# Gather of the senders ahead of the second filter layer, on TensorE, in the first edge stage of a fused graph network

**Trace summary.** The page is one execution under the profiler, slowest core; times in us unless marked ns, Lnnn a source line. Parts: engine busy times, 40 slices in busy tenths (PEclk is TensorE's granted clock), DMA queues, the critical chain, the costliest instruction groups (busy, mean ns, idle before and its releaser), DMA issues. The chain is left out here.

```text
span 1410.1 us, 21982 instructions
## 1 busy us (share of the span) xinstructions
PE 1159.3 (82%) x4881; PEld 571.2 (41%) x4936; DVE 1073.1 (76%) x2078; ACT 889.6 (63%) x1340; POOL 719.6 (51%) x796
## 2 busy tenths in 40 slices
PE   3456466999999999999999659999676888788876
PEld 2355353333333333333333336544362333333333
DVE  5799776788888888888887566333463999999997
ACT  2344366777777777777775347533385777777774
POOL 3467665788788888878887332076422011111110
PEclk9777778999999999999999879999798999999999
DMA  8311113554544445455552000000002343433342
GB/s 229 90 48 41 48 42 96 175 179 166 179 167 174 171 172 174 167 178 164 176 170 106 1 0 1 0 0 0 0 0 57 94 117 113 121 104 119 113 119 80
DMA packets 102642, 146.30 MB, mean 104 GB/s; under 512 B 18404, under 2 KB 57512, under 8 KB 102568
## 3 DMA queue, kind: packets, MB, share of 16 engines
q1 hardware_dynamic: 99592, 140.92, 31.2%
q10 hardware_dynamic: 2976, 4.59, 1.2%
HBM read 107.29 MB, written 38.17 MB: 103 GB/s over the span
## 5 line engine op out<-in xcount | busy, mean ns | idle before, releaser
L1552 PE MATMUL PS<-WORK,WT 128*128 128x512 f32 x448 | 220.9, 616 | 0.2 <-DVE WORK L964 0.2
L964 DVE SCALAR_TENSOR_TENSOR WORK<-PS,COLB,WORK 128x1024 f32<-128x1024 f32 x112 | 143.8, 1284 | 82.6 <-PE PS L1552 81.7
L1278 ACT ACTIVATE WORK<-PS,COLB 128x1024 f32<-128x1024 f32 x112 | 124.8, 1115 | 128.7 <-PE PS L1577 128.7
L1734 PE MATMUL PS<-WORK 128*128 128x512 bf16 x553 | 141.1, 387 | 60.7 <-ACT PS L1401 55.4
L699 POOL TENSOR_TENSOR WORK<-WORK 128x512 f32<-128x512 f32 x112 | 142.3, 1271 | 88.1 <-DVE WORK L964 88.1
L1137 DVE SCALAR_TENSOR_TENSOR WORK<-PS,WORK 128x1024 f32<-128x1024 f32 x112 | 136.9, 1222 | 27.6 <-PE PS L1734 16.8
L1238 ACT ACTIVATE WORK<-X,STAT 128x128 f32<-128x128 f32 (+1 forms) x256 | 105.6, 486 | 76.7 <-DVE STAT L893 75.8
L969 DVE TENSOR_TENSOR WORK<-PS,WORK 128x1024 f32<-128x1024 f32 x112 | 137.2, 1225 | 13.5 <-PE PS L1563 2.0
L1563 PE MATMUL PS<-WORK 128*128 128x512 bf16 x544 | 137.0, 382 | 2.2 <-POOL WORK L685 0.6
L651 POOL TENSOR_TENSOR STAT<-STAT,COLB 128x4 f32<-128x4 f32 (+1 forms) x64 | 64.8, 1012 | 143.9 <-DVE STAT L883 143.9
L1406 ACT COPY WORK<-PS 128x1024 f32<-128x1024 f32 x112 | 113.1, 1010 | 33.5 <-PE PS L1753 32.9
(11 more groups left out here) (222 smaller groups left out, 2265.6 us busy)
## 6 DMA issues: line engine op xcount, KB each, us to landing
WORK<-neighbour_squares SPq DMA_DIRECT2D x112, 512.0 KB, 3.8
one_hots<-WORK SPq DMA_DIRECT2D x112, 256.0 KB, 2.8
WORK<-one_hots SPq DMA_DIRECT2D x112, 256.0 KB, 2.6
WORK<-adj_dram SPq DMA_DIRECT2D x32, 256.0 KB, 3.1
WORK<-neighbour_parts SPq DMA_DIRECT2D x448, 3.0 KB
out_dram<-X SPq DMA_DIRECT2D x16, 256.0 KB, 2.9
late_maps<-WORK SPq DMA_DIRECT2D x16, 192.0 KB
WORK<-late_maps SPq DMA_DIRECT2D x32, 64.0 KB, 1.9
```

The lines of the kernel that those rows point to most:

```text
L964: nc.vector.scalar_tensor_tensor(M[w], bank(3, 2), b2c, GS, ALU.add, ALU.mult).then_inc(s_l1["prod"], 1)
L1278: nc.scalar.activation(SP[w], bank(1, 2).rearrange("p (g e) -> p g e", g=2), ACT.Exp, bias=b1c)\
L1552: last = mm(bank(3 + g), WT[:, W2, :], SP[w][:, g, :], start=True, stop=True)
L1734: last = mm(bank(2 * u + g), g4(QPARTS[v][:, w], (q // 3) * 2 + g), OHB[u][:, g * GC:(g + 1) * GC], start=False, stop=True, skip_group_che ...
```

**Timings so far.**

| what | value |
|---|---|
| median of 3 runs | 1412.58 us (1409.35 to 1414.33) |
| profiled execution, its own time | 1411.92 us |
| its span in the profile | 1410.1 us |
| granted TensorE clock, mean over the span | 0.936 |
| TensorE matmul busy | 1159.3 us (82%) |
| VectorE busy | 1073.1 us (76%) |
| ScalarE busy | 889.6 us (63%) |
| GpSimd busy | 719.6 us (51%) |

**Computes.**

```python
h = jnp.maximum(_layernorm(x, axis=-1), 0.0)          # r = h, e = A = adj
offsets = jnp.linspace(0.0, CUTOFF, NG)               # NG = 64
g = jnp.exp(coeff * (e[:, :, :, None] - offsets) ** 2)
h = softplus(jnp.einsum('bijg,fg->bijf', g, W1) + b1) - LN2
Wf = jnp.einsum('bijf,gf->bijg', h, W2) + b2
rf = jnp.einsum('bjd,fd->bjf', r, Wa)
y = jnp.einsum('bjf,bijf->bif', rf, Wf * A[:, :, :, None] ** 2)
...
```

**Modification.** In `edges1` of TensorE's program the block that gathers step k-1 is put ahead of the block that computes the second layer of step k-2. The waits and the semaphores of both blocks stay as they are, and no other engine's program changes.

```diff
             def edges1(m, k):
-                T, q, j = edge_step(m, k - 2)
-                w = k % 2
-                if on(j):
-                    pe.wait_ge(s_l1["ln"], j + 1)
-                    pe.wait_ge(s_l1["prod"], due(j))
-                    for g in range(2):
-                        last = mm(bank(3 + g), WT[:, W2, :], SP[w][:, g, :], start=True, stop=True)
-                    last.then_inc(s_l1["wf"], 1)
                 T, q, j = edge_step(m, k - 1)
                 w, v = 1 - k % 2, ((k - 1) // STEPS) % 2
                 if on(j):
                     pe.wait_ge(s_l1["cmp"], j + 1)
                     pe.wait_ge(s_l1["gs"], due(j))
                     pe.wait_ge(s_l3["c3"], T + 1)
...
                     last.then_inc(s_l1["gath"], 1)
+                T, q, j = edge_step(m, k - 2)
+                w = k % 2
+                if on(j):
+                    pe.wait_ge(s_l1["ln"], j + 1)
+                    pe.wait_ge(s_l1["prod"], due(j))
+                    for g in range(2):
+                        last = mm(bank(3 + g), WT[:, W2, :], SP[w][:, g, :], start=True, stop=True)
+                    last.then_inc(s_l1["wf"], 1)
                 T, q, n = edge_step(m, k)
                 u, v = k % 2, (k // STEPS) % 2
```

**Effect.** The kernel now needs 9.6% more time.

The changed kernel takes 1547.38 us (median of 4 runs, 1544.47 to 1548.86) against 1410.96 us for the kernel before in the same comparison: ratio 1.0962, 95% interval 1.0932 to 1.0992, or 136.4 us more. The direction was forecast; the time lies just under the range of 1552 to 1600 us. The profiled execution has a span of 1546.1 us.

What follows compares the result with a forecast made beforehand. The prediction took TensorE to pace the first edge stage at 4.60 us a step, then a TensorE-VectorE loop of 6.07 us: 1.47 us x 112 = 165 us, less a few, gave 1412.6 + 160 = 1573 us, range 1552 to 1600.

Steps and rivals of the forecast that it cites:

- the extras that hide in the new idle time: First edge stage: mean step slightly above 4.60 us before (transposes, batch changes); hidden afterwards, so growth cut from 165 to 160 us.
- The ring: First edge stage, TensorE and VectorE: gather, second layer, L964, L969, next gather closes a loop; 6.07 us against 4.60 a step.
- The gather waits for the product that reads its banks: TensorE's gather overwrites banks 5 and 6, so waits for the previous step's L969, which stands behind L964 on VectorE.
- The sum, 6.07 us a turn: Gather 1.38, second layer 1.98, L964 1.28, gap 0.10, L969 1.23, hand-overs about 0.05 each; growth 1.47 us x 112 = 165 us.
- The clock: TensorE busy about three quarters of a turn; a lower granted clock in parts would add time, hence the wider upper side.
- The other side: Wait on L969 met early as queues slide by a step; TensorE stays at 4.60 us a step, 1411 us; within 0.3%: 0.03.

**Why the prediction was right in direction and too high.**

**Main cause.** The gather went ahead of the second layer on TensorE while VectorE kept its old order, and so the two engines wait for each other once in every step. The gather overwrites the banks that VectorE's product with the squared weights reads, so it waits for that product of the step in front; on VectorE it is executed behind the product with the second layer; that waits for the second layer; and the second layer now stands behind the gather. With VectorE's two products swapped as well (and two buffers for the gathered features) the same TensorE order took 1405.6 us, against 1547.4 without that and 1410.5 for the kernel before. That undoes the whole loss, so neither TensorE's order by itself nor its weight loads are to blame.

**What failed** is the size of two terms of the sum, not the mechanism: the turn, put at 6.07 us and measured at 5.93, and the extras that hide in the new idle time, put at about 5 us and measured at 11.4. Both made the forecast too high, 160 us of growth where 136.4 were measured.

**The ring: each turn is gather, second layer, the product with the second layer, the product with the squared weights, next gather.** Right. The trace shows 5.92 us a turn where a step took 4.60, with hand-overs of 0.04 to 0.11 us, though the profile names "issue" (92.6 of 111.0 us of idle time) and not VectorE ahead of most gathers. What shows the ring is one extra multiply on VectorE, put at three places. Between the two products of the changed kernel, so inside the ring, it made every plain step 0.40 us longer and the kernel 90.9 us (44 us by these 0.40 us, the rest by steps at a lower clock). Behind both products of the same kernel it cost nothing (1545.1 us). Between the two products of the kernel before it cost nothing either (1407.3 us), although it was busy for 102.8 us there.

The Trainium skill, "TensorE: Matmul & The Clock Gate", states in "Architectural detail: the array is 16× 32×32, not 1× 128×128" and in "Step-by-step: what each phase is for" that VectorE is strict first in, first out, and that TensorE may pull weight loads ahead but keeps matmuls in program order. The traces agree: the extra multiply between the products waited for nothing but its own last run, and yet began behind the product ahead of which VectorE had been idle for 2.18 us; and the second layer's first weights load at 604.05, while the gather's matmuls run to 604.44.

**The gather waits for the product that reads its banks, and that product stands behind the other one on VectorE.** Right, with one tie more than the prediction named: the product that the gather waits for also waits for the other one by a semaphore, as both use the one buffer. A second buffer for the gathered features alone brought nothing (1548.8 us); with the two products swapped and that wait moved back by a step as well, the loss was gone (1405.6 us).

**The sum, 6.07 us a turn.** This was the first term mis-sized, too large: it measured 5.92 to 5.93. The gather up to the next matmul was put at 1.38 us, as it stood ahead of the first layer, and took 1.32 ahead of the second; the second layer was put at 1.98 and took 1.88, as the load of its first weights now hides behind the gather; the hand-overs came out 0.01 or 0.02 us longer together. The 0.14 us that are left, in 112 steps, are 16 of the 24 us by which the forecast growth was off.

**The mean step before is a little above the plain one, and such extras hide in the new idle time, so a few us come off.** The step was right, its size was the second term mis-sized. Before, one step in seven took 5.46 us, as TensorE had the matmuls of the graphs' late rows to fit in; the mean step was 523.03 / 111 = 4.71 us, 12.4 us above 111 steps of 4.60. After, the same steps took mostly 6.07, and the whole stage is only 1.0 us above 111 steps of 5.93. So 11.4 us were to be taken off, not 5, which is 6 more of the 24 us; one more comes from counting 112 steps where 111 lie between the first and the last. The account from the two traces: 111 x (5.93 - 4.60) - 11.4 = 136.2 us, measured 136.4.

**The clock.** It was given as a reason for a wide upper side, and over the stage it stayed at 1.00, as before. One step alone, of 7.86 us, ran in part at a lower clock, 1.9 us over a plain one. The reserve was not baseless, only not needed here: with the extra multiply in the ring, which makes a plain step 0.40 us longer, the clock over the stage was 0.93.

**The other side: the queues slide by a step and the time is 1411 us.** Did not happen: the gather began to load its weights 0.07 us after the end of the product that it waits for. With VectorE's order unchanged nothing lets the queues slide.

**What to carry to other kernels.**

Two engines that execute in order and hand each other two products per step should take them in the same order where the banks between them hold one step. Whether a second set of banks would make a crossed order harmless is not shown. Here gather then second layer on both took 4.51 us a step, and second layer then gather on both 4.60; crossed, with the gather first on TensorE 5.93 us and with it first on VectorE 5.85 us, the sum of all four instructions and their hand-overs. With the order crossed only on VectorE, TensorE's being that of the kernel before, the whole kernel took 1537.8 us. Before an order is changed on one engine, follow each wait to the instruction it names, then to the one in front of that on its engine, and see whether the path comes back; if it does, add up its terms from starts to starts, and compare with the mean step and not with the plain one.

**What the runs showed of the hardware.**

TensorE did the same step in less time with the bf16 gather ahead of the f32 second layer. TensorE is full in both cases (with the orders matched on both engines), and a plain step takes 4.51 us against 4.60. From the gather to the next matmul it is 1.31 us (607.48 to 608.79) against 1.38 ahead of the first layer, and from the second layer to the next 1.81 (608.79 to 610.60) against 1.83 (607.38 to 609.21). Over the stage that is 515.53 us between the first and the last product against 523.03, and the kernel with both orders changed is 0.4% faster than the one before. That TensorE's order saves this, and not VectorE's, is read from the two timelines; no run changed one without closing a ring.

The time of the second layer goes by what stands right ahead of it. In the kernel before, its four matmuls span 1.98 us in each of the 72 steps of the trace in which the radii's product with 3-row weights is ahead of them, but 1.88 us in the 27 in which a 128-row f32 product is, where its first weights load before it begins:

```profile
299.61 0.19 PEld L1552 LDWEIGHTS PS<-WORK,WT 128*128 128x128 f32 x1 [0.24 <-issue]
...
300.03 1.88 PE L1552 MATMUL PS<-WORK,WT 128*128 128x512 f32 x4
```

So the 1.88 us is no matter of bf16 ahead of f32.

A VectorE instruction with nothing left to wait for started earlier here than one that waits for the instruction in front. The extra multiply started 1.20 us after the product in front of it, before that product's end at 1.28; the product that waits for it by a semaphore started 1.39 us after. That same product, when the extra multiply stood between and its wait had been met for 0.5 us, began 0.08 us before the multiply's end, so it is the wait and not the kind of instruction. The Trainium skill, "VectorE: DVE Perf Modes", "The DRAIN you can't avoid", says that the semaphore costs nothing extra in a chain of VectorE copies; on these products the measurement differs, by 1.39 - 1.20 = 0.19 us.

The clock fell where each step had 0.4 us more idle time. In the changed kernel TensorE stood idle about 1.4 us a step and had a granted clock of 1.00 over the stage; in the traces of all four kernels with crossed orders and no multiply between the products, none to three of the 111 steps were slow ones. With the multiply between the products it stood idle about 1.8 us a step (1.77 us ahead of the slow gather), and every third or fourth step ran in part at the lower level of 1.2 GHz: a gather of 2.57 us for 1.46, a step of 8.02 us for 6.33, and a clock of 0.93 over the stage. What in that longer step lets the clock fall is not shown; no run varied it further.
